# A two-pass mixture-of-experts and window-attention block: the last token group is turned and weighed four tokens a round, and each part clears two spare blocks instead of ten

### Which function is being tuned?

```python
def ffn(x, Wg, bg, W1, b1, W2, b2):
    xt = x.reshape(-1, 128)
    scores = softmax(xt @ Wg + bg)
    topk_probs, topk_idx = top_k(scores, 2)
    h = gelu(einsum('nd,edh->enh', xt, W1) + b1[:, None, :])     # 8 experts, h = 512
    eo = einsum('enh,ehd->end', h, W2) + b2[:, None, :]
    sel = take_along_axis(transpose(eo, (1, 0, 2)), topk_idx[:, :, None], axis=1)
    return einsum('nk,nkd->nd', topk_probs, sel).reshape(x.shape)

def attn(x, Wq, Wk, Wv, Wo):        # window of RADIUS + 1 = 9 positions, scores / 0.56
    q, k, v = heads(x @ Wq), heads(x @ Wk), heads(x @ Wv)
    wts = softmax(einsum('bhsd,bhswd->bhsw', q, k_win) / 0.56)   # masked before position 0
    return einsum('bhsw,bhswd->bhsd', wts, v_win) @ Wo

x = x + 0.5 * ffn(layernorm(x), ...)
x = x + attn(layernorm(x), ...)
x = x + 0.5 * ffn(layernorm(x), ...)
```

### What does the change do?

SPARE falls from 10 to 2, so the block of zero rows that is written behind the eight expert regions of each of the seven parts has 2 x 128 rows instead of 10 x 128. The plan clips the first row of a tile at the start of these spare rows, so every tile without an expert reads the same one or two blocks. Group q = 7 is turned in four rounds of four tokens, into banks 4 and 5 with its logits in bank 6, as the groups of the first pass are; it had eight rounds of two tokens. The order strings of all five engines are new (those of VectorE and GpSimd are shown whole, the other three are left out).

```diff
--- before.py
+++ after.py
@@ -46,7 +46,7 @@
 JH = J // CH
 KV = J + RADIUS
 SLOT_TILE = 256
-SPARE = 10
+SPARE = 2
 TAIL = P
 ROW = 288
 Q = 4
@@ -64,40 +64,40 @@
 
 
 PE_ORDER = (
...
 )
 DVE_ORDER = (
-    "rrrrrhrhrrrrrrrrrrrhhrrrrrrrrhhrrrrrhhrhrrrrrrhhhrrrrrererreeeehhhheerrrrherererrrerrereeeeerrrrerererrerhhhee"
-    "eeeppehheeppeppepeeeeeehheeeeeeaaaaahaeaaahhheaeaeaaeaaeaaeaeaeppeaaheaeaeppeppeapeaaaahaaeaaaaaeaaaaahaaeaaaa"
-    "haaarrareaaaahhaaaeaaeaeaeaeaeaeaearaeraraepperrehhaeaappeppepaahhaaeaaaaaaahhaaaaaaaaaaaaaaarraaraaeahhaaeaea"
-    "aeaaeaeaaeaeaeaaeaeaearererereaaaarahhappaaaaappapphphaaaaaarahaaahraarrraarrrraraaahahaaeaaeaaeaeaaeaaearerre"
-    "rrrhhrareraerraeraaeehheaaaaeaaeaaaeaaaaaaaeaaahhaaaeaarrereheererrerrrrerherherrhreeeeeeeeeeeehheeeehheeeeeep"
-    "peeppeeeeeeeeeeeeeeepepeepepeepepeepepeeeeeeeeeeepppp"
+    "rrrrrrrhhrrrrrrrrrrhhrrrrrrrrhhrrrrhrhrrrrhrrhhhrrrrrrererreerrrrehhrehehrrrrrerrehrrerrerrererreeeeeeeeeeehhh"
+    "eppehheeppeppephheeeeaaheeehhheaaeaahaheeaaeaeaeaaeaeaeaeahaeaeappeaeapaapeppeaaaapaahaaaaaeaaaaaaaaaaaeaaaarr"
+    "aaaaraaaaeaeaaeaaeahheaaaeaaaearereraerrehhaaeaaaeaeaaaeaaeaaahhaaaaeaaaaeaarrpperehhpeppppheerrrrrerraehahhar"
+    "ararrraeahhaaaeaeaaeaeaaaeaeaeaaeaeaaehheaaeaaeaeaaaaaaaaaaaaaaaaaaarrreppeeeppeppepheehrrerarraahhrraaararrar"
+    "raeaheahaeaeaeaaeaaeaeaaeaheaeaheaaaaaeaeaaaeaaaaaaaeaaaaaeaeaarrereeeeeeeehhrerererrrhhrerrerrreehhhheeeppeep"
+    "epeeeppeeppeeeeeeeeeeeeeeeeeeeeeepepeeepepeeeeeeepppp"
 )
 ACT_ORDER = (
...
 )
 POOL_ORDER = (
-    "sssssyysyysyyyyyyyyyyyyyysyyyyyysyyyyyyyyyysyyyyyyyyysysysyyyyysyyyyyyyyyysyyysyyyyyyyyyyyyyssssssssyyyyyyyyyy"
-    "yyyyyyyyyyssssssssyyyyyyyysyysyyyysyyyssssyyyyyysyyyyyysyyyyyyyyyyysssyyyyyyyyyyyysyyyyyysssyyyyyyyyyyyyyyyyyy"
+    "ssssssyyyyysyyyyyyyyyyyyyyyysyyysyysyyyyyysysyysyyyyyyysyyyyyysyyyyyysyyyyyyyyyyyyysyyysyysyssssyyyyysyyyssysy"
+    "ysyyyysyyyyysyyyssyyyyyyyyysssyyyyysyyyyysyyysyysyyysyyyyyyyyyyyysssssyyyyyyyyyyyyyyysyyyyyssyyyyyyyyyyyyyyyyy"
     "yyyyyyyyyyyy"
 )
 SP_ORDER = (
...
 )
 
@@ -318,11 +318,18 @@
 
         turn_bank = bank[5][:, 0:2 * P]
 
+        def by_quads(q):
+
+            return q < G or q == 2 * G - 1
+
+        def quad_no(q, i):
+            return min(q, G) * QUADS + i
+
         def logit_bank(q):
-            return bank[6][:, 0:J * E] if q < G else bank[5][:, 2 * P:2 * P + J * E]
+            return bank[6][:, 0:J * E] if by_quads(q) else bank[5][:, 2 * P:2 * P + J * E]
 
         def rank_bank(q):
-            return bank[6][:, J * E:(2 * J + 1) * E] if q < G else bank[5][:, 0:(J + 1) * E]
+            return bank[6][:, J * E:(2 * J + 1) * E] if by_quads(q) else bank[5][:, 0:(J + 1) * E]
 
         score_bank = bank[6:8]
 
@@ -647,10 +654,13 @@
                     yield
 
             def copy_turned(q):
-                if q < G:
-                    act.wait_ge(logits_made, q)
+                if by_quads(q):
+                    if q < G:
+                        act.wait_ge(logits_made, q)
+                    else:
+                        act.wait_ge(qkv_done, G * KV)
                     for i in range(QUADS):
-                        act.wait_ge(quads_turned, q * QUADS + i + 1)
+                        act.wait_ge(quads_turned, quad_no(q, i) + 1)
                         act.copy(xnT_p[:, 4 * i:4 * i + 4, 1:1 + P], bank[4 + i % 2][:].rearrange("p (j n) -> p j n", n=P)
                                  ).then_inc(quads_ready, 1)
                         yield
@@ -776,8 +786,11 @@
                     yield
 
             def turn_quad(q, i):
-                n = q * QUADS + i
-                pe.wait_ge(norm_r.xn_ready, 2 * n + 2)
+                n = quad_no(q, i)
+                pe.wait_ge(norm_r.xn_ready, q * PAIRS + 2 * i + 2)
+                if q >= G and i == 0:
+                    pe.wait_ge(slots_ready, q)
+                    pe.wait_ge(qkv_ready, G * KV)
                 if n >= 2:
                     pe.wait_ge(quads_ready, n - 1)
                 for j in range(4):
@@ -788,7 +801,9 @@
             def quad_logits(q, i):
                 if q and i == 0:
                     pe.wait_ge(slots_ready, q)
-                pe.wait_ge(quads_ready, q * QUADS + i + 1)
+                if q >= G and i == 0:
+                    pe.wait_ge(attn_added, G * CH)
+                pe.wait_ge(quads_ready, quad_no(q, i) + 1)
                 for j in range(4 * i, 4 * i + 4):
                     ins = pe.matmul(logit_bank(q)[:, j * E:(j + 1) * E], xnT_p[:, j, 1:1 + P], wg_sb[:], start=True, stop=True)
                 if i == QUADS - 1:
@@ -909,11 +924,14 @@
                 pe.transpose(bank[6][:, 0:E * HC], b1_rows, ident[0:E * HC, 0:E * HC]).then_inc(b1_turned, 1)
                 pe.wait_ge(b1_ready, 1)
                 yield
-                yield from turn_quad(0, 0)
-                for i in range(QUADS):
-                    if i + 1 < QUADS:
-                        yield from turn_quad(0, i + 1)
-                    yield from quad_logits(0, i)
+                def turn_and_weigh(q):
+                    yield from turn_quad(q, 0)
+                    for i in range(QUADS):
+                        if i + 1 < QUADS:
+                            yield from turn_quad(q, i + 1)
+                        yield from quad_logits(q, i)
+
+                yield from turn_and_weigh(0)
                 for q in range(G):
                     for i in range(QUADS):
                         if q:
@@ -923,7 +941,7 @@
                             yield from turn_quad(q + 1, i)
                     yield from rank(q)
                 for q in range(G, 2 * G):
-                    yield from make_logits(q)
+                    yield from turn_and_weigh(q) if by_quads(q) else make_logits(q)
                     yield from rank(q)
 
             def prepares():
@@ -1351,8 +1369,9 @@
                     yield
                 yield
                 did(dve.tensor_tensor(m.row, m.row, m.row2, ALU.add))
-                did(dve.scalar_tensor_tensor(out=tile_row[:, cols], in0=m.unit, scalar=float(P),
+                did(dve.scalar_tensor_tensor(out=m.row, in0=m.unit, scalar=float(P),
                                              in1=m.row, op0=ALU.mult, op1=ALU.add))
+                did(dve.tensor_scalar(tile_row[:, cols], m.row, float(E * REGION[p]), None, ALU.min))
                 dve.tensor_tensor(tile_expert[:, cols], m.expert, m.expert2, ALU.add).then_inc(plan_ready, 1)
                 yield
```

More of the change, by code:

```diff
@@ L66 @@
 PE_ORDER = (
[L67 to L75, removed]
+    "rrrrrrrrrrrrrrrrrrerrrrrrrrreeeeeeeeeeeeerereerreeeereeeeeeeeeeeeeerrrreeeeeereeeeeeeeeeeeeeeeeeeeeeeeeeeeeeee"
@@ new lines @@
+    "eeeeeeeeeeeeeeeeeeeeeeeeeeeeeeeeeeeeeeeeeeeeeeppeeppeppppepeepepeepepepeeeeeepaeeeeeeeeeeepaeeeeaeeaaaaeeaepep"
+    "epeeeepeeeeaeaeeeeaeeeeeeeeeeeeeeeeeeeeeeeaaeeeeaaeeeeeaaapppppaapaapapapeapaapaapaaapeaapaapepaaaapaaaarpeeee"
+    "epeepeeeeeeeeeeeaeeaarerererereareereereeeeearaaeeeeeeaaaeeeeeaaaaeaaaeeeaeeaaeeaaaaeeeaaeaaeeeeeeeeeeeeeeeree"
+    "reerrpprpprpprperperpepepeerpepepeeeeeaapaaaapepepaapepeeeeeeeeeeeeeeeeeaeeeeaaeeeeeeaeeeeeaeeaeeaaeaeeaaaaaaa"
+    "aaaaaaaaaaaaeeeeeeeeeeeereeeeeeeeeeeeeeereereepeeperperpprpepeperprprpepeperpeaapaapeaaaapepepepeeeeeeeeeeeeee"
@@ L76 @@
+    "eeeeeeeeaaeeeeaeeeeeeeeaeeeeeeeeeeaeeaaeeaaaeeeeeeeeeaaeaaeeaaaeeaaeaaeeaaaeeeaaeeaaeeeeeeeeeeeeeeereeeereeeee"
+    "eeeerrrrrreeeeeereeeeeeeeeeeeeeeeeeeeeeeeeeeeeeeeeeeeeeeeeeeeeeeeeeeeeeeeeeeeeeeeeeeeeeeeeeeeeeeeeeeeeeeeeeeee"
+    "eeeeeeeeeeeeeeeeeeeeeeeeeeeeeeeeeeeeeeeeeeeeeeeeeeeeeeeeeeeeeeeeeeeeeeeeeeee"
 )
 DVE_ORDER = (
-    "rrrrrhrhrrrrrrrrrrrhhrrrrrrrrhhrrrrrhhrhrrrrrrhhhrrrrrererreeeehhhheerrrrherererrrerrereeeeerrrrerererrerhhhee"
-    "eeeppehheeppeppepeeeeeehheeeeeeaaaaahaeaaahhheaeaeaaeaaeaaeaeaeppeaaheaeaeppeppeapeaaaahaaeaaaaaeaaaaahaaeaaaa"
@@ L84 @@
 )
 ACT_ORDER = (
[L86 to L90, removed]
@@ L91 @@
-    "eeeeeeeeeeeeeeeheeeeeeeeeeeheeeeeeeeeeeeeeeeeeeeeeeeeeeeeeeeeeeeeeeeeeeeeeeeeeeeeeeeeeeeeeeeeeeeeeeeeeee"
+    "rrrrrrrrrrhhrrrrrrrrrrrrrrehrrhrrrrrrrrrrhrheeeeeerrrrrrrrrrererreeeeeheeheeeeeeehreeeeeeeeeeeeeeeeeeeeeeeheee"
+    "eeeeeheeeeeeeeeehppppppepppppppppepeeppepeppepeheeepeeeheepeeehepepeapepeeeheeeeeeeeeeeeeeeeaaaeeeeepppppppppp"
+    "apapppppppaapppaappepprrrrrepapepeeeerreereerhhrererrreerreaeeaareeeeeeeaaheeaeeaeeaaeeeeeheerrrrrrrrreerheeer"
+    "pprpppprpppprpppprprpppeperppeehpeepppphpepeeaeeeeeeeeheeeeeeeaaaeeeaaaaaaeeeereereeerrreereerrreehreeepppprep"
@@ L92 @@
+    "prpperpppppppreperphrpppprepeppphpepaeeeepeeeeeeeeeeeheeeeeeeeaaaeeeeeeeeaaeeaaeeeeeaaeeeeeerreerrerreereerrer"
+    "hhrreeereeeeeeeeeeeeheeheeeeeeeeeeeeeeeeeeeeeeeeeeeeeeeeeeeeeeeeeeeeeeeeeeeeeeeeeeeeeeeeeeeeeeeeeeee"
 )
 POOL_ORDER = (
-    "sssssyysyysyyyyyyyyyyyyyysyyyyyysyyyyyyyyyysyyyyyyyyysysysyyyyysyyyyyyyyyysyyysyyyyyyyyyyyyyssssssssyyyyyyyyyy"
```

(6 more changed lines are left out.)

### What did one profiled run look like?

How to read it: one execution, slowest core, us unless ns; L and a number is a source line. 1 busy time by engine, 2 the same in 40 slices (tenths; PEclk the granted TensorE clock), 3 DMA queues, 4 the chain that set the end, 5 groups by cost and what they waited for, 6 DMA issues and landing times.

```text
span 1077.5 us, 22506 instructions
## 1 busy us (share of the span) xinstructions
PE 877.7 (81%) x6345; PEld 738.6 (69%) x6345; DVE 645.2 (60%) x1309; ACT 499.9 (46%) x1215; POOL 674.2 (63%) x593
## 2 busy tenths in 40 slices
PE   3426997999887999988989649898968969983993
PEld 3425886888676877876768546687856857872883
DVE  5757165233586988998889989687951601310332
ACT  4443654565343737466365145645315534431442
POOL 3376777767787873556686466256766565755562
PEclk9999989999998999999999879999987989995997
DMA  8913423642134210441121211322222224632773
GB/s 283 264 58 77 89 69 80 159 89 76 49 91 120 61 45 17 98 115 33 34 59 33 94 61 33 58 53 65 52 55 61 62 73 83 157 107 61 186 191 128
DMA packets 170344, 96.44 MB, mean 90 GB/s; under 512 B 137696, under 2 KB 154390, under 8 KB 169332
## 3 DMA queue, kind: packets, MB, share of 16 engines
q1 hardware_dynamic: 152276, 59.29, 23.3%
q0 software_dynamic: 17952, 35.71, 10.9%
HBM read 25.77 MB, written 52.35 MB: 73 GB/s over the span
## 4 chain that ended last, share of the span: by engine, by line
PE 24%; DVE 12%; issue 12%; POOL 11%; DMA 9%; ACT 1%; POOLq 0%; SPq 0%; DVEq 0%; ACTq 0%
PE bank L966 11%; POOL x_sorted L579 9%; DMA x_sorted<-hl,slots_all 7%; PE bank L949 6%; POOL y_pairs L596 2%; DVE prod L1162 2%; DVE prod L1151 2%; PE bank L854 2%; DVE y_sb L1412 1%; PE bank L960 1%; DMA y_pairs<-y_sb,tile_ids 1%; PE bank L867 1%; DVE prod L1197 1%; PE bank L840 1%; DVE smax L1183 1%
## 5 line engine op out<-in xcount | busy, mean ns | idle before, releaser
L596 POOL DMA_INDIRECT y_pairs<-y_sb,tile_ids x305 | 364.2, 1194 | 219.1 <-issue 136.8
L756 ACT ACTIVATE h_f<-bank,b_cols 128x256 f32<-128x256 f32 (+1 forms) x736 | 263.8, 439 | 311.0 <-PE bank L949 301.9
L579 POOL DMA_INDIRECT x_sorted<-hl,slots_all x256 | 301.4, 1177 | 169.0 <-issue 83.4
L966 PE MATMUL bank<-w_sb,h_f 128*128 x2440 | 336.5, 290 | 2.2 <-ACT h_f L756 2.1
L966 PEld LDWEIGHTS bank<-w_sb,h_f 128*128 128x128 f32 x2440 | 299.6, 198 | 21.8 <-issue 3.2
L949 PE MATMUL bank<-xsT,w_hl 128*128 128x256 f16 (+1 forms) x2208 | 248.7, 264 | 24.9 <-DMA xsT<-x_sorted 23.6
L949 PEld LDWEIGHTS bank<-xsT,w_hl 128*128 x2208 | 196.8, 102 | 53.4 <-issue 30.5
L1412 DVE TENSOR_TENSOR y_sb<-bank,tile_ids 128x256 f32<-128x256 f32 (+1 forms) x184 | 68.8, 375 | 258.4 <-PE bank L966 192.6
L960 PE MATMUL bank<-b_hl,ones_b 64*128 x184 | 48.8, 265 | 59.9 <-DVE y_sb L1412 59.7
L960 PEld LDWEIGHTS bank<-b_hl,ones_b 64*128 64x128 f16 x184 | 17.1, 93 | 97.2 <-issue 93.5
L1197 DVE TENSOR_TENSOR prod<-score,qkv 128x2304 f32<-128x2304 f32 x32 | 81.5, 2548 | 0.2
(11 more groups left out here) (159 smaller groups left out, 846.3 us busy)
## 6 DMA issues: line engine op xcount, KB each, us to landing
y_in<-y_pairs SPq DMA_DIRECT2D x28, 512.0 KB, 4.7
x_sorted<-no_rows SPq DMA_DIRECT2D x7, 720.0 KB, 9.0
y_pairs<-y_sb,tile_ids POOLq DMA_INDIRECT x305
x_sb<-in_L_attn_x SPq DMA_DIRECT2D x4, 1024.0 KB, 6.1
x_sorted<-hl,slots_all POOLq DMA_INDIRECT x256
x_sorted<-no_rows SPq DMA_DIRECT2D x56, 72.0 KB, 1.6
out<-x_sb SPq DMA_DIRECT2D x3, 1024.0 KB, 5.0
xsT<-x_sorted SPq DMA_TRANSPOSE x184
```

The lines of the kernel that those rows point to most:

```text
L579: pool.indirect_dma_start(out=x_sorted[p], out_offset=bass.IndirectOffsetOnAxis(ap=slots_all[:, at:at + 1], axis=0), in_=hl[:, c % 2, i // ...
L596: pool.indirect_dma_start(out=y_pairs, out_offset=bass.IndirectOffsetOnAxis(ap=tile_ids[:, t.n % IDS, i, 0:1].bitcast(U32), axis=0), in_=y ...
L756: ins = act.activation(h_part(t, b)[:, k, :], bank[h_banks.uses[u][0]][:, k * t.slots:(k + 1) * t.slots], ACT.Gelu, bias=b1_cols[:, bass.d ...
L966: ins = pe.matmul(into[:, half, :], h_part(t, c // t.per)[:, c % t.per, half * P:(half + 1) * P], w2_flat[:, bass.ds((e * HC + c) * D, D)] ...
```

### What were the times without the change?

| | before |
|---|---|
| median of the timed runs | 1079.24 us (1075.61 to 1083.73) |
| profiled execution: own time, span | 1079.21 us, 1077.5 us |
| granted TensorE clock, mean | 0.931 |
| PE busy | 877.7 us (81%) |
| DVE busy | 645.2 us (60%) |
| POOL busy | 674.2 us (63%) |
| ACT busy | 499.9 us (46%) |
| chain that ended last | PE 24%; DVE 12%; issue 12%; POOL 11%; DMA 9% |

### What was predicted before the run?

TensorE's own work, 877.7 us, was taken to hardly change, so only its idle time, about 200 us, and the end could move. With 4 us won at the start and 11 in the middle: 1079 - 15 = 1064 us, range 1040 to 1088.

### Did it help?

New time over old: 1.0286, so slower.

| | before | after |
|---|---|---|
| median of the timed runs | 1079.38 us (1073.78 to 1083.73) | 1110.25 us (1103.23 to 1116.31) |
| profiled execution: own time, span | 1079.21 us, 1077.5 us | 1111.72 us, 1110.0 us |
| granted TensorE clock, mean | 0.931 | 0.912 |
| PE busy | 877.7 us | 887.2 us |
| DVE busy | 645.2 us | 646.6 us |

The kernel became slower by 2.9% (ratio 1.0286, 95% interval 1.0251 to 1.0321), some 31 us. VectorE does the same work in both. TensorE is busy 9.5 us longer, on the same 6345 products and at a lower mean clock; the other 23 us of the longer span are idle time of TensorE.

What follows compares the result with a forecast made beforehand.

Steps and rivals of the forecast that it cites:

- The start: At the first row scatters: fewer cleared bytes give back 4 us of one 4.94 us scatter, so first tiles start earlier.
- The middle: Beside the attention: more expert tiles alongside it win 11 us of roughly 24 us of TensorE idle time in two windows.
- The end: Behind the last row scatter of q = 7: the 95 us tail stays, and the wait ahead changes little.
- the named way to the other side: In the attention: eight more tiles delay q = 7, five bursts run late in a row, about 5 us each: 1093 us.
- The code itself: At q = 7: four rounds instead of eight save perhaps 3 us between turn and slots; none of it counted.

### Why was the prediction wrong?

It forecast 1064 us (1040 to 1088), faster; the kernel took 1110.25 us, slower by 2.9%. It took TensorE's busy time as fixed: that rose by 9.5 us (887.2 instead of 877.7), and TensorE's idle time by 23 us, where 15 fewer were forecast.

**The cause.** It is the new order of instructions between tile 48 and tile 68, that is in part 2 of the first expert pass (parts are counted from 0). The changed code in the old order of instructions took 1073.34 us; with only this stretch of the order new it took 1107.35 us. Part of these 34 us belongs to the join, a wait of 11.4 us at 303 us that the changed kernel hasn't got, so the joins without it count as well: the changed code with the new order up to tile 48 took 1078.99 us, up to tile 84 1108.96 us, up to tile 136 1099.91 us, and all through 1110.25 us, the last three with intervals that overlap. Some 30 us come in between tile 48 and tile 84, and no further loss is shown behind it. In the new order TensorE has 18 of the 20 steps of group 1's preparation and 44 attention steps ahead of tile 58's first product, where the old order had none of that preparation and 12 attention steps (attention steps are counted from the start of the kernel); VectorE has 58 attention steps ahead of tile 56's result instead of 23. So tiles stop: no tile is loaded between 356.18 and 412.42 us, tile 64 comes at 427 us instead of 358, and part 3 starts at 477 us instead of 440. But the results of part 2 are what group 2 is prepared from. Its y_in load goes from 453.12 to 509.09 us and its first keys product from 523 to 562 us. VectorE, the full engine of these stages, has in the meantime no attention of group 2 to do. In the changed kernel, between 480 and 560 us:

```profile
480.00:520.00 40.00, 31.09 (x216) 26.80 (x217) 29.01 (x57) 11.55 (x29) 26.60 (x21) 0.91 0.40 98
520.00:560.00 40.00, 34.41 (x212) 28.72 (x210) 18.22 (x63) 28.87 (x77) 25.39 (x25) 0.79 0.26 70
```

and in the kernel before:

```profile
480.00:520.00 40.00, 35.90 (x192) 28.52 (x193) 34.32 (x47) 23.26 (x59) 25.05 (x18) 0.96 0.12 38
520.00:560.00 40.00, 36.24 (x204) 27.67 (x204) 33.28 (x48) 22.21 (x47) 28.52 (x22) 1.00 0.19 49
```

VectorE is busy for 47.2 us instead of 67.6: 20 us are lost in these two windows alone. By 640 us it has worked for 421.6 us in the changed kernel and for 449.7 in the one before, 28 us less. In the changed code with only the stretch new it has worked 419.4 us by then, and 451.0 with the old order throughout, 32 us less, close to the 34 us by which these two kernels differ. That the late start of group 2 is what carries the loss to the end is read from the traces: its first keys product comes 5 us later with the new order up to tile 48, 37 us later with it up to tile 84 and 40 us later with the stretch alone, and these kernels end 6, 36 and 34 us later.

Order has this power because a step that waits holds back what stands behind it. In the kernel with only the stretch new, TensorE stood still for 11.4 us ahead of a window sum of the attention, with tile 48 loaded since 291.90 us and its first product behind that sum, at 319.95 us. In the changed kernel the second half of tile 57's first layer ran at 411.48 us, once TensorE had been through the key sums that end at 410 us, and tile 61 was loaded at 412.42 us, though the last row scatter of its part had been issued at 258 us. The Trainium skill, "PSUM — Partial Sum Buffer", section "Engine vs sequencer instructions", says that "ScalarE/VectorE/GpSimdE queues are strict FIFO" and that matmuls start in program order. The traces agree for TensorE.

**The start: wrong.** It counted 4 us for a row scatter of 4.94 us, which it put down to the clears of spare blocks ahead of it. With a fifth of the bytes cleared, that scatter took 5.12 us and the first tile was loaded 0.8 us earlier; with the new code in the old order the first tile came no earlier at all (91.71 us, 91.58 before). Being next to each other in time was the only evidence. What the traces show in its place is a long instruction of VectorE beside that scatter, the split of the weights: it takes 4.41 us, starts 0.3 us before the scatter (49.71 and 50.01 us) and ends 0.83 us before the scatter's end. The change left it as it was.

**The middle: this step failed.** It counted 11 us of TensorE's idle time as won, because more tiles lay beside the attention by the tiles that stand ahead of its first and last step in VectorE's order (34 instead of 44, 123 instead of 115). How 11 comes out of these counts it didn't say. The counts are right and say the wrong thing. "Attention earlier" was read as "more work in the shade of VectorE"; but of two streams that feed each other in turn, tiles of part n and attention of group n, moving one ahead holds the other back. Where the two orders cross in between, at tiles 56 to 60, was not looked at, and there the new order holds tiles back that the next group needs. The totals of a long stretch hide this. In place of 11 us won, the order from tile 48 to tile 84 cost some 30 us.

**The end: half right.** The tail behind the last row scatter stayed (95 us forecast, 97 measured), and the five bursts of q = 7 in a row did leave TensorE idle: busy 3.94 of 20 us between 920 and 940. That was the named way to the other side, at 1093 us. It took these bursts at 5 us each, 14 us over the time before; the five took 36.6 us (904.21 to 940.80 us), 7.3 each. They aren't the main cause: with the old order from tile 84 on, in which they don't run in a row, the kernel still took 1108.96 us. With the old order from tile 136 on, which leaves the five in a row, it took 1099.91 us, 10 us less than the changed kernel, with an interval that overlaps. The same way also said that q = 7 would come late, and it did, by 61 us (its slots at 902 instead of 841 us). But in that kernel with the new order only up to tile 84, q = 7's slots came 30 us earlier and the time was the same; so the lateness of q = 7 doesn't set the end by itself.

**The code itself: right to count little.** Four rounds instead of eight and eight fewer blocks per part, in the old order, made the kernel faster by 0.7% (0.9932, 0.9897 to 0.9967), some 7 us. That this is near the 4 us counted for the start is luck, as the start gave nothing. Which of the two gave it wasn't run; tiles drift up to 7 us ahead over the whole span, with no single place.

**What fell on the way.** The first explanation from the traces was that group 3 is prepared behind the first tiles of the part of two groups. Putting that preparation ahead made the kernel slower still, 1141.34 us, and the kernel with the new order only up to tile 84, in which group 3's attention starts 42 us earlier, was no faster. The largest lateness in the two traces (81 us, at group 3's attention) was partly absorbed again. The tiles of the changed kernel don't show the loss plainly either: they are 37 us late at the start of part 3, 76 us at tile 84, 7 us at tile 96 and 36 us at tile 144. In the kernels that were joined back to the old order at tile 68 or 84 a lateness does stay, from tile 104 on at 34 to 38 us.

**What stays open:** whether the 10 us by which the old order from tile 136 on was faster are real, and what in it gives them; what the five bursts in a row cost alone; how much the new order with only tiles 48 to 68 put back would take, which wasn't run; and whether within these tiles it is TensorE's order or VectorE's that does it, since the five strings were changed together.

### What carries over to other kernels?

When a change replaces a static order, compare the milestones that feed other stages (when each part's last tile is done, when the next stage's load can go), not how many steps lie beside each other over a long stretch. Look at where the two orders cross: work pulled ahead on an engine holds back what stands behind it, and if the next round of the pulled work depends on that, the gain can be lost and more. To find a loss in a static schedule, join the old and the new order at several points and see between which of them the time rises; a delay read from the two traces alone may be one that is absorbed, and a join can bring a wait of its own, so join from both sides.

### What did the runs show of the hardware that was not expected?

The long row scatter near 50 us (4.94 us before, 5.12 us after, its neighbours 0.96) doesn't grow or shrink with what the clears in front of it move: DMA was busy for 0.86 of the time from 30 to 60 us before and for 0.31 after, and the scatter took as long. It goes with the split of the weights on VectorE, an instruction with two tensors of SBUF as inputs. Before, beside the scatter of 50.01 us:

```profile
49.71 4.41 DVE L1292 SCALAR_TENSOR_TENSOR w_hl<-qkv,w_hl 128x4096 f16<-128x4096 f32 x1
```

After, beside that of 49.73 us:

```profile
49.60 4.41 DVE L1310 SCALAR_TENSOR_TENSOR w_hl<-qkv,w_hl 128x4096 f16<-128x4096 f32 x1
```

The scatter ends 0.83 us behind the split before (54.95 and 54.12 us) and 0.84 us behind it after (54.85 and 54.01 us), and it is as long in all eight kernels that were run (4.94 to 5.14 us), always beside the split. That the split holds the scatter back is read from these times; no run moved the one away from the other.
